# Late biases as one stacked product each, the third block's projection ahead of the first token's, all score pairs on VectorE

**Trace summary.** The page is one execution under the profiler, slowest core; times in us unless marked ns, Lnnn a source line. Parts: engine busy times, 40 slices in busy tenths (PEclk is TensorE's granted clock), DMA queues, the critical chain, the costliest instruction groups (busy, mean ns, idle before and its releaser), DMA issues.

```text
span 371.6 us, 6982 instructions
## 1 busy us (share of the span) xinstructions
PE 350.1 (94%) x2310; PEld 308.1 (83%) x2310; DVE 269.7 (73%) x594; ACT 185.4 (50%) x473; POOL 165.7 (45%) x204
## 2 busy tenths in 40 slices
PE   8899999999999999998998996999999999999895
PEld 8798988979898988886555555899998999999784
DVE  2832344879578575866777997857788999997976
ACT  1565555556556565555362211342344777676531
POOL 4542246762744556646101400634652344446843
PEclk9999999999999999999999996998999999999999
DMA  8970052288990000060003003000236376474222
GB/s 300 414 221 3 1 197 84 113 273 230 338 330 3 3 0 3 2 226 0 2 3 111 1 3 113 0 6 30 87 105 239 116 238 208 149 255 143 68 75 71
DMA packets 30334, 44.21 MB, mean 119 GB/s; under 512 B 3824, under 2 KB 25056, under 8 KB 30304
## 3 DMA queue, kind: packets, MB, share of 16 engines
q1 hardware_dynamic: 29344, 41.18, 33.4%
q0 software_dynamic: 960, 2.64, 2.3%
HBM read 33.78 MB, written 10.04 MB: 118 GB/s over the span
## 4 chain that ended last, share of the span: by engine, by line
PE 65%; DVE 22%; issue 5%; ACT 4%; POOL 2%; DVEq 0%; ACTq 0%; POOLq 0%
PE psum L1081 18%; PE psum L1002 16%; PE psum L1220 4%; PE psum L986 4%; PE psum L1260 4%; PE psum L1245 4%; PE psum L1038 3%; PE psum L1206 3%; DVE h_hi L2146 3%; DVE h_lo L2148 3%; PE psum L932 2%; PE psum L1139 2%; DVE w_lo L2131 1%; PE psum L975 1%; POOL rs L1423 1%
## 5 line engine op out<-in xcount | busy, mean ns | idle before, releaser
L1637 DVE TENSOR_TENSOR patch_lo<-psum,patch_hi 126x384 fp32r<-126x384 f32 x72 | 31.9, 484 | 55.0 <-ACT patch_hi L683 55.0
L1002 PE MATMUL psum<-conv_hi,patch_hi 126*128 126x258 f32 x180 | 54.0, 300 | 0.0
L1540 POOL TENSOR_TENSOR w_lo<-w_raw,w_hi 128x512 fp32r<-128x512 f32 x23 | 32.3, 1405 | 45.8 <-ACT w_hi L837 45.7
L1433 POOL TENSOR_TENSOR redsum<-redsum,cen 128x258 f32<-128x258 f32 x32 | 25.7, 803 | 60.6 <-ACT cen L693 60.6
L1002 PE MATMUL psum<-conv_hi,patch_lo 126*128 126x258 f32 x180 | 51.1, 284 | 0.0
L1002 PE MATMUL psum<-conv_lo,patch_hi 126*128 126x258 f32 x180 | 50.9, 283 | 0.0
L1002 PEld LDWEIGHTS psum<-conv_lo,patch_hi 126*128 126x128 f32 x180 | 34.2, 190 | 0.0
L1002 PEld LDWEIGHTS psum<-conv_hi,patch_hi 126*128 126x128 f32 x180 | 34.1, 189 | 0.0
L1002 PEld LDWEIGHTS psum<-conv_hi,patch_lo 126*128 126x128 f32 x180 | 34.0, 189 | 0.0
L722 ACT ACTIVATE kv<-psum 128x512 f32<-128x512 f32 x36 | 21.6, 599 | 24.0 <-PE psum L1081 24.0
L693 ACT ACTIVATE cen<-psum 128x258 f32<-128x258 f32 x36 | 13.9, 387 | 39.1 <-PE psum L1002 39.1
(11 more groups left out here) (336 smaller groups left out, 1027.6 us busy)
## 6 DMA issues: line engine op xcount, KB each, us to landing
w_raw<-in_L_ffn_W_dram SPq DMA_DIRECT2D x14, 1024.0 KB, 5.4
lines<-in_x_dram SPq DMA_DIRECT2D x6, 1764.0 KB, 8.1
x_rows<-zeros SPq DMA_DIRECT2D x1, 3770.0 KB, 20.9
y_rows<-zeros SPq DMA_DIRECT2D x1, 3072.0 KB, 23.2
x_block<-x_rows SPq DMA_DIRECT2D x6, 260.0 KB, 4.4
y_rows<-y_block SPq DMA_DIRECT2D x4, 256.0 KB, 5.9
out_dram<-h SPq DMA_DIRECT2D x5, 128.0 KB, 1.7
conv_raw<-in_L_tok_conv_w_dram SPq DMA_DIRECT2D x1, 588.0 KB, 3.9
```

What stands on the lines that cost most here:

```text
L1002: last = nc.tensor.matmul(dst, p, w, start=(m == 0), stop=(m == len(passes) - 1))
L1433: nc.gpsimd.tensor_tensor(redsum[:, w % 2, :], redsum[:, w % 2, :], cen[:, t % CEN_RING, :], ALU.add).then_inc(red_summed, 1)
L1540: nc.gpsimd.tensor_tensor(lo(u), raw, hi(u).bitcast(F32), ALU.subtract).then_inc(pool_lo_done, 1)
L1637: V.tensor_tensor(patch_lo[0:K, t % 2, a:b, :], psum[0:K, PATCH_BANK[(2 * t + g) % 3], 0:(b - a) * P].rearrange("p (k t) -> p k t", t=P), ...
```

**Timings so far.**

| What | Value |
|---|---|
| median of 3 runs (lowest to highest) | 373.39 us (371.66 to 373.88) |
| time of the profiled execution | 373.63 us |
| span of its profile | 371.6 us |
| TensorE busy | 350.1 us (94%) |
| VectorE busy | 269.7 us (73%) |
| ScalarE busy | 185.4 us (50%) |
| GpSimd busy | 165.7 us (45%) |
| mean granted TensorE clock | 0.984 of full |
| chain that ended last | TensorE 65%, VectorE 22%, issue 5%, ScalarE 4%, GpSimd 2% |

**Reference program.**

```python
q  = _ln(red, g, b) @ la_wq                         # red: mean of a block's nine patches
kv = _ln(win, g, b) @ la_wkv                        # nine patches of each block
attn = softmax(q * C**-0.5 . k over the nine patches)          # 8 heads
local_out = red + (attn . v) @ la_proj_w + la_proj_b            # one row for each block
gkv = _ln(local_out, g, b) @ ga_wkv                 # class token attends to the four blocks
cls_out   = cls + (softmax(gq . gk) . gv) @ ga_proj_w + ga_proj_b
patch_out = local_out @ mod_w + mod_b
h = concatenate([patch_out, cls_out])               # five tokens
q, k, v = h @ Wq + bq, h @ Wk + bk, h @ Wv + bv
scores = q . k / sqrt(dk) + rel_emb[...]            # 5 x 5 pairs of tokens, 16 heads
h = _layernorm(h + softmax(scores) . v)             # then the experts
```

**Modification.** Four things change. (1) The biases of the five tokens' query, key and value, of the last two blocks' tokens and of the class token are put into PSUM by one rounded-type product each: GpSimd splits each bias row into a rounded value, kept in the upper partitions, and its remainder, kept in the lower ones, and a matrix with two rows of ones adds the two. The last two blocks' tokens and the class token then only need a copy by ScalarE, where VectorE or GpSimd added a bias. (2) The first token's projection moves from step 38 to 39, behind the third block's, and the others move with it; late transposes alternate between two PSUM banks. (3) Query and key are projected together and the value by itself; all pair products are VectorE's, in a place of their own and at other steps, and GpSimd has none. (4) The product of query and key bias becomes eight more columns of the query's weight, made once at step 9, in place of a product and a reduction for each block.

```diff
-        aq = sb("aq", [P, T, C])
-        akv = sb("akv", [P, T, 2 * C])
+        aqk = sb("aqk", [P, T, 2 * C])
+        av = sb("av", [P, T, C])
...
+        late_bias = sbt("late_bias", [P, 5 * C], F32R)
+        pick = sbt("pick", [P, P], F32R)
...
 
 
-        QKV_STEP = (38, 40, 45, 51)
-        PAIR_STEP = (47, 48, 51, 55)
+        QKV_STEP = (39, 42, 44, 51)
+        OWN_STEP = (42, 47, 51, 55)
+        OTHER_STEP = (None, 49, 51, 55)
+        WIDEN_STEP = 9
         WARM = {48: 4}
         WARM_ATTEND = 10
         WARM_GATE = (6, 4, 4)
@@ -392,7 +395,7 @@
         GATT = GKV_STEP[NW - 1] + 1
         CLASSO = GATT + 2
         SPLIT0 = NT + 2
-        LOW_STEP = (39, 41, 43, 45)
+        LOW_STEP = (41, 44, 45, 46)
         STEPS = CLASSO + 6
 
...
@@ -416,12 +419,7 @@
 
             found = []
             for kind, w in extras(s - 1):
-                if (kind, w) == ("qkv", NW - 1):
-                    found.append((kind, w, 1))
-                else:
-                    found += [(kind, w, part) for part in range(2 if kind == "qkv" else 1)]
-            if s == QKV_STEP[NW - 1] + 2:
-                found.insert(0, ("qkv", NW - 1, 0))
+                found += [(kind, w, part) for part in range(2 if kind == "qkv" else 1)]
             if s == BIAS_STEP:
                 found.append(("kv_bias", 0, 0))
             if s == KEY_STEP:
...
 
             return sum(item not in DVE_RESULTS for item in result_order[:result_order.index((kind, w, part)) + 1])
 
-        DVE_RESULTS = (("proj", NW - 1, 0), ("gkv", NW - 1, 0), ("gproj", 0, 0))
-        LATE_RESULT = result_order.index(("proj", NW - 1, 0))
+        DVE_RESULTS = (("proj", NW - 1, 0), ("gkv", NW - 1, 0))
+        LATE_RESULT = result_order.index(("proj", NW - 2, 0))
         LATE_BANK = (6, 7, 1)
 
...
+        def biased(kind, w):
+
+            return kind == "gproj" or kind == "mod" and w >= NW - 2
+
+        LATE_TURN = turn_order.index(("proj", NW - 2))
+        LATE_TURN_BANK = (5, 0)
+
+        def turn_bank(i):
+
+            return TURN_BANK if i < LATE_TURN else LATE_TURN_BANK[(i - LATE_TURN) % 2]
 
...
                     nc.scalar.activation(gkv_sb[:, w, :], src[:, 0:H8 + C], ACT.Copy).then_inc(result_copied, 1)
                 elif kind == "qkv":
-                    dst = aq[:, w, :] if part == 0 else akv[:, T - 1 - w, :]
+                    dst = (aqk, av)[part][:, T - 1 - w, :]
                     nc.scalar.activation(dst, src[:, 0:dst.shape[1]], ACT.Copy).then_inc(result_copied, 1)
+                elif biased(kind, w):
+                    nc.scalar.activation(hs[:, NW if kind == "gproj" else w, :], src[:, 0:C], ACT.Copy
+                                         ).then_inc(result_copied, 1)
                 else:
                     nc.scalar.activation(res[:, ("proj", "mod", "gproj").index(kind), :], src[:, 0:C],
                                          ACT.Copy).then_inc(result_copied, 1)
...
                 last.then_inc(projected, 1)
 
+            def add_bias(i, a, b):
+
+                pe.wait_ge(late_bias_split, 3)
+                nc.tensor.matmul(psum[:, result_bank(i), 0:b - a], pick[:], late_bias[:, a:b], start=True, stop=False)
+
             def qkv_bias(w, part):
 
                 i = result_order.index(("qkv", w, part))
-                if w == 0:
-                    pe.wait_ge(qkv_loaded, 16 * 6)
                 wait_bank(pe, i)
-                a, b = (0, C) if part == 0 else (C, 3 * C)
-                nc.tensor.matmul(psum[:, result_bank(i), 0:b - a], ident[:], row["qkv_b"][:, a:b], start=True, stop=False)
+                a, b = (0, 2 * C) if part == 0 else (2 * C, 3 * C)
+                add_bias(i, a, b)
 
...
                 if i >= 1:
-                    pe.wait_ge(turn_copied, i)
-                    if turn_order[i - 1][0] == "kv":
-                        pe.wait_ge(turn_lo_done, kv_turns[i])
+                    last = i - 1 if i <= LATE_TURN else i - 2
+                    pe.wait_ge(turn_copied, last + 1)
+                    if turn_order[last][0] == "kv":
+                        pe.wait_ge(turn_lo_done, kv_turns[last + 1])
                 if kind == "kv":
...
                     else:
-                        pe.wait_ge(token_done, min(w, NW - 1) + 1)
+                        pe.wait_ge(result_copied, copied("mod", w) if w < NW else copied("gproj", 0))
                     src = hs[:, w, :]
                 for k in range(KC):
-                    last = nc.tensor.transpose(psum[:, TURN_BANK, k * P:(k + 1) * P],
+                    last = nc.tensor.transpose(psum[:, turn_bank(i), k * P:(k + 1) * P],
                                                src[:, k * P:(k + 1) * P], ident[:])
                 last.then_inc(turned, 1)
 
...
+                    if biased(kind, w):
+                        at = 3 * C if kind == "mod" else 4 * C
+                        add_bias(i, at, at + C)
                 elif part == 0 and w < NW - 1:
                     qkv_bias(w, 0)
                     qkv_bias(w, 1)
-                elif part == 0 and w == NW:
+                elif part == 1 and w == NW:
...
-                                         C if part == 0 else 2 * C)}[kind]
+                                 "qkv": (qkv_w[:, :, 0:2 * C] if part == 0 else qkv_w[:, :, 2 * C:3 * C],
+                                         2 * C if part == 0 else C)}[kind]
                     passes = [(turn_f[:, b, k * P:(k + 1) * P], wt[:, k, :]) for k in range(KC)]
                 if kind == "gkv" and w == 0:
                     pe.wait_ge(gwv_centred, 1)
...
                 if s == QKV_STEP[NW - 1] - 1:
+                    qkv_bias(NW - 1, 0)
                     qkv_bias(NW - 1, 1)
-                    qkv_bias(NW - 1, 0)
                 if s == CLASSO + 1:
                     qkv_bias(NW, 0)
...
+            link(nc.gpsimd.memset(pick[:].bitcast(F32), 0.0))
+            for at in (0, P // 2):
+                link(nc.gpsimd.memset(pick[at:at + 1, :].bitcast(F32), 1.0))
...
                         power(rs[:, w:w + 1], ve[:, w:w + 1], rstd_done)
-                for w in range(1, NW):
-                    if s == pairs_step(w):
-                        pool.wait_ge(result_copied, copied("qkv", w, 1))
-                        pool.wait_ge(pairs_scored, w)
-                        pool.wait_ge(agg_done, sum(NP * v + SUM + 1 < s for v in range(NW)))
-                        if GATT < s:
-                            pool.wait_ge(gagg_done, 1)
-                        pair_products(nc.gpsimd, w, False, max(0, w - POOL_PAIRS), w).then_inc(pool_paired, 1)
-                if s == TOKEN_STEP[NW - 1]:
+                if s == NT - 2:
+                    pool.wait_ge(qkv_loaded, 16 * 6)
                     pool.wait_ge(mod_loaded, 16 * 2)
-                    pool.wait_ge(result_copied, copied("mod", NW - 1))
-                    nc.gpsimd.tensor_tensor(hs[:, NW - 1, :], res[:, 1, :], row["mod_b"][:], ALU.add
-                                            ).then_inc(last_token_done, 1)
+                    low = slice(P // 2, P)
+                    for n, (name, at) in enumerate((("qkv_b", 0), ("mod_b", 3 * C), ("gproj_b", 4 * C))):
+                        cut = slice(at, at + row[name].shape[1])
+                        link(nc.gpsimd.tensor_copy(late_bias[:, cut], row[name][:]))
+                        nc.gpsimd.tensor_tensor(late_bias[low, cut], row[name][low, :], late_bias[low, cut].bitcast(F32),
+                                                ALU.subtract).then_inc(late_bias_split, 1)
+                        pool.wait_ge(late_bias_split, n + 1)
                 if s == CLASSQ - 1:
                     pool.wait_ge(var_done, VAR_ORDER.index(("class", 0)) + 1)
...
                 link(V.tensor_tensor(score[:, 0], score[:, 0], by_patch, ALU.mult))
                 settle()
-                link(V.tensor_tensor(score[:, 0], score[:, 0], qbk[:].unsqueeze(1).broadcast_to([P, NP, H8]), ALU.add))
+                link(V.tensor_tensor(score[:, 0], score[:, 0], q_sb[:, w % 2, C:].unsqueeze(1).broadcast_to([P, NP, H8]),
+                                     ALU.add))
                 settle()
...
-
-                dve.wait_ge(result_copied, max(copied("qkv", w, 0), copied("qkv", w, 1)))
-                first = max(0, w - POOL_PAIRS)
-                if w:
-                    dve.wait_ge(pairs_scored, w)
-                settle()
-                link(pair_products(V, w, True, 0, w + 1))
-                if first:
-                    link(pair_products(V, w, False, 0, first))
-                settle()
-                by_head = prod.rearrange("p n (h d) -> p n h d", h=H16)
-                ins = V.tensor_reduce(att_raw[:, w, :, T - 1 - w:T].rearrange("p h j -> p j h"),
-                                      by_head[:, 0:w + 1], AX_X, ALU.add)
-                if w:
-                    link(ins)
-                    dve.wait_ge(pool_paired, w)
```

(168 more changed lines are left out.)

**Forecast.** One chain of VectorE, TensorE and ScalarE turns between 176 and 221 us was taken to set the attention's start; 373.4 - 3.1 - 0.3 + 0.1 = 370.1 us, range 368.2 to 372.6.

**Outcome.** New time over old: 0.9951, so close to no change.

The changed kernel took 370.7 us in the median of 9 runs (369.44 to 372.01), against 372.25 us in 9 runs of the kernel before on the same chip: a ratio of 0.9951, with a 95% interval of 0.9932 to 0.997. The forecast of 370.1 us was near in time, but its gain of 3.3 us was about twice what came: 1.8 us by the ratio. That the time still came within 0.6 us is luck: the forecast was reckoned from 373.4 us, and the kernel before took 1.1 us less in these runs.

A forecast was written before the change was run, and what follows sets the result against it.

The forecast's parts named there:

- the 3.1 us forecast there: First stretch, up to the transpose of the fourth block's aggregate at 197.71: TensorE ends last, gain about 3.1 us.
- TensorE saves 0.95 us on each of three tokens: First stretch: full-precision bias of 1.29 us replaced by a stacked pair of about 0.35, 2.85 us less together.
- VectorE reaches the last aggregate near 193.5: First stretch: VectorE gets there near 193.5 instead of 197.51, the first pair filling its wait for the exponentials.
- TensorE, by its remaining work, comes to the last transpose at about 194.6: End of the first stretch: TensorE reaches the fourth block's transpose at about 194.6, before at 197.71, and ends last.
- GpSimd's split costs 0.1 us: Between two patch sums: bias split of an estimated 5 us may slow VectorE's patch work; 0.1 us loss allowed.
- The delay of over 3 us: Strongest opposite case: split delays the last patch sum, moved pairs lengthen VectorE's stretch, no gain, near 375 us; no chance given.
- The stretch from the class aggregate to the last score gains 0.3 us: Second stretch, 207.6 to 221.06: all pairs on VectorE sum to 7.65 us against 7.96, gain about 0.3.
- GpSimd's product of 1.96 us: Second stretch: VectorE was said to wait through this product, its own beside it taking 2.79 us against 1.23 alone.
- The new order and the key bias bring time: First stretch, VectorE: order exchanged and key bias (0.43 and 0.42 us) removed, third block's sum starts near 180.75, not 183.33.

**Why the forecast was right in direction and twice too large in gain.**

The main cause of the measured gain is the cheaper biases on TensorE's path. With full-precision biases in their place, and without the split that the new ones need, the changed kernel took 372.41 us, a ratio to the kernel before of 0.9989 (0.9968 to 1.0011); with the new biases it took 370.62, a ratio of 0.995 on the same chip. The main cause of the missing half is that most of TensorE's saved work turned into waiting ahead of the last block's transpose. From ScalarE's copy of the last patch tile to that transpose TensorE's busy time fell by 2.17 us (26.33 to 24.16), its idle time rose by 1.71 (2.31 to 4.02), and 0.46 of the 3.1 us forecast there arrived. Of the idle time 0.92 us came from GpSimd's split of the biases and 0.50 from a wait for ScalarE's copies; the other 0.29 is open.

That the time was hit within 0.6 us is luck beside this: the forecast took 373.4 us for the kernel before, which measured 372.25.

- **TensorE saves 0.95 us on each of three tokens, 2.85 in all.** Right in mechanism, too large in size: between two kernels without the late patch sum, one with the new biases and one with full-precision ones, the last transposes lie 2.26 us apart and the scores 2.57. That includes up to 0.62 us for the biases of the last two blocks' tokens, which the kernel before did not have on TensorE, so 1.95 to 2.26 is left for the three tokens. The trace gives a new bias of 256 columns 0.12 us of the chain and a full-precision one 0.43 at the same place, and 1.29 us to a full-precision one of 768. The Trainium skill says in "FP8 and Floating Point Precision", section "TensorE Precision Notes", that true float32 makes four passes through the array. The trace agrees roughly: 1.29 us is 3.6 times three pieces of 0.12.
- **VectorE reaches the last aggregate near 193.5 instead of 197.51.** Nearly: it ended at 194.61, late by the delayed patch sum, and at 193.31 with the split moved earlier. The third block's sum no longer waits 1.76 us and the key bias is off VectorE. As forecast, TensorE and not VectorE ended last.
- **TensorE, by its remaining work, comes to the last transpose at about 194.6.** This step failed: it came at 197.80, where it had been at 197.71. The forecast took 3.1 us of work away, where 2.17 went, and left out what TensorE's instructions wait for. All of the path began late by the patch sum. And the fourth low-part product of the experts' weights, now right ahead of the transpose, waited for ScalarE's copies. With this product made later the transpose came 1.81 us sooner, 0.50 of it waiting and 1.31 the product's own work. That work stood ahead of the transpose before the change as well; moving it away is a further gain, not a loss undone, and no run puts the low-part products back to their old steps. With the split earlier too the transpose came at 194.49, 25.46 us behind the last tile's copy instead of 28.18; that this is near the forecast is chance, as it holds 1.31 us of work less than the forecast's sum.
- **GpSimd's split costs 0.1 us.** Mis-sized: it costs 0.92. Its work took about the 5 us that were estimated (5.7 by the chain: 0.79, 1.87, 0.50, 0.80, 1.01, 0.75), but GpSimd could begin it only at 164.02, after a product of 2.25 us in the same step, and the sum of the last tile waited behind it until 171.03. With the three splits at steps 30, 32 and 33 the transpose and the scores both came 0.92 us sooner. The delay of over 3 us that the forecast named as its strongest opposite did not come.
- **The stretch from the class aggregate to the last score gains 0.3 us.** Somewhat more: 0.63 (13.48 to 12.85). With the pairs alone moved to VectorE in the kernel before, it was 0.35 and the time 0.9981 of before (0.9964 to 0.9998); the rest came with other parts of the change, among them the class token's sum leaving VectorE. One reading of the forecast was wrong: VectorE did not wait through GpSimd's product of 1.96 us but worked beside it and waited 0.17, as this row of the timeline before shows:

```profile
209.73 0.69 DVE L1758 TENSOR_REDUCE att_raw<-prod 128x32 f32<-128x512 f32 x1 [0.17 <-POOL prod L505]
```

  What GpSimd cost came later: a product of four pairs took VectorE 2.79 us beside GpSimd and 1.14 without. The Trainium skill, "Trainium Architecture — The Big Picture", section "What this means for kernel authors", calls the port pair of VectorE and GpSimd an exclusive lock; the trace agrees in that VectorE lost 1.6 us to a GpSimd product of 1.8 that had begun just before (210.55 and 210.66), while a product of VectorE's that began ahead of GpSimd's (207.61 and 207.74) took 0.96, as it does alone.
- **The new order and the key bias bring time.** Hardly in this kernel: in the run with full-precision biases everything else of the change stood, VectorE had its aggregate 5.5 us before the transpose (193.38 and 198.86), and the scores came 52.34 us behind the last tile's copy, against 52.12 before. They made room on an engine that was no longer what ended the stretch.

By distances to the scores the account is: 2.57 from the biases, less 0.92 for the split that they need, less 0.22 for all the other parts taken together, is 1.43 us. As up to 0.62 of the 2.57 undoes what only the run with full-precision biases carried, the other parts lie between a loss of 0.22 and a gain of 0.40. What remains open is how much of the times of the runs with moved work (368.34, 368.26 and 367.9 us) is theirs: their traces explain 0.92, 1.81 and 2.73 us, and in two profiles of the changed kernel what follows the scores took 149.7 us, with the granted clock at 0.72 from 226 to 232 us, and 147.5, with it at 1.00.

**What to carry to other kernels.**

Where one engine's wait ends last, forecast its queue instruction by instruction, with what each waits for, and not as a sum of its work; filler work placed just ahead of the critical instruction puts its own length and its own waits in front of it. When preparatory work is added on a helper engine, look for the latest step whose output the main path needs from that engine, and put the work well before it. Judge small edits by the distance between two marks of the trace around them, where the rest of the run varies by more than the edit is worth.

**What the runs showed of the hardware that was not expected.**

TensorE's granted clock at the same place of the same kernel differs from one execution to the next. In the first profile of the changed kernel it was 0.50, which is 1.2 GHz, from 228 to 230 us, after TensorE had idled 2.66 us for VectorE's first weighted values; ten products of the attention then took 3.70 us of the chain. In the second profile TensorE had idled 2.64 us at the same place and kept 1.00, or 2.4 GHz. GpSimd's subtraction with a rounded result took 1.87 us on half of the partitions (64x768), 2.4 ns a column; its subtractions of the experts' weights on all of them (128x512) took 1.42 us in the mean of 23, 2.8 ns a column: half the partitions did not make it half as long.
